# Experts two chunks at a time, with the normalisation on ScalarE and the bias on VectorE

**Trace summary.** The page is one execution under the profiler, slowest core; times in us unless marked ns, Lnnn a source line. Parts: engine busy times, 40 slices in busy tenths (PEclk is TensorE's granted clock), DMA queues, the critical chain, the costliest instruction groups (busy, mean ns, idle before and its releaser), DMA issues.

```text
span 3138.2 us, 34088 instructions
## 1 busy us (share of the span) xinstructions
PE 2791.8 (89%) x10096; PEld 1645.3 (52%) x10096; DVE 1800.8 (57%) x4146; ACT 1603.0 (51%) x2793; POOL 433.2 (14%) x456
## 2 busy tenths in 40 slices
PE   4899899898999898998989898998989898986998
PEld 3455555555555555555555554555555554544666
DVE  4566565656566565656565655656565656643443
ACT  2465555565555555555655555555556555551111
POOL 1010010202020100102020201002020202013555
PEclk9999999999999999999999999999999999995555
DMA  9100000100000000000000000000010101001111
GB/s 178 31 13 5 3 18 0 21 0 17 3 14 4 10 6 1 16 0 16 0 13 3 13 4 8 8 0 15 0 16 0 12 3 12 4 6 49 60 57 28
DMA packets 60769, 52.47 MB, mean 17 GB/s; under 512 B 12620, under 2 KB 53389, under 8 KB 60545
## 3 DMA queue, kind: packets, MB, share of 16 engines
q1 hardware_dynamic: 47106, 34.81, 4.8%
q0 software_dynamic: 13568, 16.80, 3.8%
HBM read 24.51 MB, written 38.34 MB: 20 GB/s over the span
## 4 chain that ended last, share of the span: by engine, by line
PE 70%; DVE 12%; ACT 11%; issue 6%; SPq 1%; POOL 0%; DMA 0%; DVEq 0%; POOLq 0%; ACTq 0%
PE bank L457 25%; PE bank L531 11%; PE bank L503 7%; PE bank L545 4%; PE bank L498 4%; PE bank L572 4%; PE bank L657 3%; PE bank L564 3%; ACT sq L724 3%; PE bank L487 2%; PE bank L655 2%; ACT rs L732 2%; ACT rs L729 2%; DVE n L1035 2%; PE bank L649 2%
## 5 line engine op out<-in xcount | busy, mean ns | idle before, releaser
L531 PE MATMUL bank<-hid,w2s 128*128 128x512 f32 x1024 | 485.7, 593 | 0.0
L1363 POOL DMA_INDIRECT slot_rows<-row,slot x128 | 130.1, 1016 | 2471.7 <-DVE slot L1230 2435.9
L710 ACT ACTIVATE hid<-bank,zb 128x512 f32<-128x512 f32 x512 | 336.7, 683 | 123.0 <-PE bank L457 121.0
L503 PE MATMUL bank<-sq,mean_all 128*128 128x512 f32 x576 | 317.9, 634 | 87.3 <-ACT sq L724 86.7
L531 PEld LDWEIGHTS bank<-hid,w2s 128*128 128x128 f32 x1024 | 191.9, 189 | 157.0 <-issue 121.6
L457 PE MATMUL bank<-n_hi,up_hi 128*128 128x512 f32 x512 | 239.6, 468 | 38.8 <-DVE n_hi L1040 36.7
L729 ACT ACTIVATE rs<-bank,eps_tower 128x512 f32<-128x512 f32 x256 | 175.7, 686 | 174.7 <-PE bank L503 172.6
L1035 DVE SCALAR_TENSOR_TENSOR n<-bank,zmix,rs 128x512 f32<-128x512 f32 x128 | 95.7, 748 | 254.3 <-ACT rs L732 251.9
L693 ACT ACTIVATE ek<-bank,zcol 128x512 f32<-128x512 f32 x128 | 88.0, 687 | 280.5 <-PE bank L457 280.5
L457 PE MATMUL bank<-n_hi,up_lo 128*128 128x512 f32 x512 | 218.2, 426 | 0.0
L503 PEld LDWEIGHTS bank<-sq,mean_all 128*128 128x128 f32 x576 | 92.6, 190 | 238.0 <-ACT sq L724 228.6
(11 more groups left out here) (289 smaller groups left out, 5770.9 us busy)
## 6 DMA issues: line engine op xcount, KB each, us to landing
slot_rows<-void_row SPq DMA_DIRECT2D x16, 660.0 KB, 14.1
out_rows<-plain SPq DMA_DIRECT2D x32, 256.0 KB, 2.3
w1s<-slot_rows SPq DMA_DIRECT2D x8, 660.0 KB, 4.0
xin<-slot_rows SPq DMA_DIRECT2D x8, 660.0 KB, 4.0
out_rows<-hid,idp POOLq DMA_INDIRECT x160
rows<-in_emb,idx POOLq DMA_INDIRECT x136, 3.9
slot_rows<-row,slot POOLq DMA_INDIRECT x128, 2.2
w1s<-in_w SPq DMA_DIRECT2D x1, 1024.0 KB, 9.0
```

Source lines behind the costliest of these rows:

```text
L503: pe.matmul(banks[s][b][:], mean_all[:], sq[s][:], start=True, stop=True).then_inc(s_var[s], 1)
L531: mm = pe.matmul(banks[s][3][:], w2s[:, l, j, :], hid[s][:, j, :], start=False, stop=j == FB - 1)
L710: act.activation(hid[s][:, j, :], banks[s][b][:], ACT.Relu, bias=zb1[:, l, j:j + 1]) \
L1363: pool.indirect_dma_start(slots_dram, bass.IndirectOffsetOnAxis(ap=slot[s][:, q:q + 1], axis=0), row[s][:, q, :], None, bounds_check=E * S ...
```

**Starting point.**

| what | before |
|---|---|
| median of 3 runs | 3140.56 us (3139.67 to 3142.74) |
| span of the profiled execution | 3138.2 us |
| TensorE busy | 2791.8 us (89%) |
| VectorE busy | 1800.8 us (57%) |
| ScalarE busy | 1603.0 us (51%) |
| GpSimd busy | 433.2 us (14%) |
| load of the first expert's rows on the chain, start and length | 2864.47, 4.04 us |
| bias matmuls (L657) on the chain at one place of successive loop passes | 2903.78, 2936.73, 2969.77 us |

**Task.**

```python
def ffn(x, switch_w, switch_b, expert_w, expert_b):     # x = layernorm(h)
    xf = x.reshape(N, D)                                # N = 16384, D = 128, E = 16
    probs = softmax(xf @ switch_w.T + switch_b)
    route_probs, routes = max(probs), argmax(probs)
    pos = ...                                           # place of the token in its expert's list
    keep = pos < capacity                               # int(1.2 * N / E) = 1228
    buf = zeros((E, capacity, D)).at[routes, pos].set(xf)
    y = einsum('ecd,efd->ecf', buf, expert_w) + expert_b[:, None, :]
    out = where(keep, y[routes, pos], xf) * route_probs
out = h + ffn(layernorm(h))
```

**Patch.** The expert loop takes two chunks as one batch, and four experts in one loop body. ScalarE does the normalisation as `x * r + (-m * r)`, for which the row's column `D` now holds `-m * r` in place of the mean; it evicts two transposed chunks in one instruction. The biases are loaded to all 128 partitions; VectorE writes `bias * p + x` to the output buffer ahead of the product, and then adds `product * p`. The bias matmul goes. GpSimd waits once for two chunks, and the scatter's limit is put into a register once, ahead of the loop.

```diff
-        ebs = sbuf("ebs", [1, E, D])
+        ebs = sbuf("ebs", [P, E, D])
...
+        BATCHES = 2 * CHUNKS
...
-                for dst, src in ((ews[:], ew), (ebs[:], eb)):
+                for dst, src in ((ews[:], ew), (ebs[:], eb.rearrange("a e d -> (a e d)").partition_broadcast(P).rearrange("p (e d) -> p e d", d=D))):
...
-                    sp.wait_ge(f_o, e2 * (2 * CHUNKS) + (b + 1) * CHUNKS + 4)
+                    sp.wait_ge(f_o, e2 * (2 * CHUNKS) + (b + 1) * CHUNKS + 8)
...
-            def expert_chunk(e, c, cc):
-                pe.wait_ge(f_xf, e * CHUNKS + c + 1)
-                pe.transpose(ftr[cc % 4][:, 0:P], xfn[cc % 4][:, 0:P], ident[:]).then_inc(f_tr, 1)
-            def expert_product(e, c, cc):
-                pe.wait_ge(f_xT, e * CHUNKS + c + 1)
-                pe.wait_ge(f_o, e * CHUNKS + c + 1)
-                o = fyb[cc % 4][:, 0:P]
-                pe.matmul(o, xfT[cc % 4][:, 0:P], ews[:, bass.ds(e, 1), :].rearrange("p a d -> p (a d)"),
-                          start=True, stop=False)
-                pe.matmul(o, ones_r[:], ebs[0:1, bass.ds(e, 1), :].rearrange("p a d -> p (a d)"),
-                          start=False, stop=True).then_inc(f_y, 1)
+            def expert_turn(e4, i):
+                pe.wait_ge(f_xf, e4 * BATCHES + i + 1)
+                for c in range(2):
+                    mm = pe.transpose(ftr[i % 4][:, c * P:(c + 1) * P], xfn[i % 4][:, c * P:(c + 1) * P], ident[:])
+                mm.then_inc(f_tr, 1)
+            def expert_product(e4, i):
+                e = e4 * 4 + i // (CHUNKS // 2)
+                pe.wait_ge(f_xT, e4 * BATCHES + i + 1)
+                pe.wait_ge(f_o, e4 * (2 * BATCHES) + 2 * i + 2)
+                for c in range(2):
+                    o = fyb[i % 4][:, c * P:(c + 1) * P]
+                    mm = pe.matmul(o, xfT[i % 4][:, c * P:(c + 1) * P],
+                                   ews[:, bass.ds(e, 1), :].rearrange("p a d -> p (a d)"), start=True, stop=True)
+                mm.then_inc(f_y, 1)
...
+            with pe.Fori(0, E // 4) as e4:
+                for i in range(BATCHES + 1):
+                    if i < BATCHES:
+                        expert_turn(e4, i)
+                    if i >= 1:
+                        expert_product(e4, i - 1)
...
-            with act.Fori(0, E // 2) as e2:
-                for i in range(2 * CHUNKS):
-                    act.wait_ge(f_tr, e2 * (2 * CHUNKS) + i + 1)
-                    act.activation(xfT[i % 4][:, 0:P], ftr[i % 4][:, 0:P], ACT.Copy).then_inc(f_xT, 1)
+            def norm_batch(e4, i):
+                b, c = i // (CHUNKS // 2), 2 * (i % (CHUNKS // 2))
+                if c == 0:
+                    act.wait_ge(f_in[b % 2], e4 * 32 + (b // 2) * 16 + 16)
+                x_ = xin[b % 2]
+                for k in range(2):
+                    last = act.activation(xfn[i % 4][:, k * P:(k + 1) * P], x_[:, c + k, 0:D], ACT.Identity,
+                                          bias=x_[:, c + k, D:D + 1], scale=x_[:, c + k, D + 1:D + 2])
+                last.then_inc(f_xf, 1)
+            def evict_batch(e4, i):
+                act.wait_ge(f_tr, e4 * BATCHES + i + 1)
+                act.activation(xfT[i % 4][:, 0:2 * P], ftr[i % 4][:, 0:2 * P], ACT.Copy).then_inc(f_xT, 1)
+            with act.Fori(0, E // 4) as e4:
+                for i in range(BATCHES + 1):
+                    if i < BATCHES:
+                        norm_batch(e4, i)
+                    if i >= 1:
+                        evict_batch(e4, i - 1)
...
-                dve.tensor_copy(row[s][:, :, D], mv[s][:, :, 0]).then_inc(r_dve[s], 1)
+                dve.scalar_tensor_tensor(out=row[s][:, :, D], in0=row[s][:, :, D + 1], scalar=-1.0, in1=mv[s][:, :, 0],
+                                         op0=ALU.mult, op1=ALU.mult).then_inc(r_dve[s], 1)
...
+            def bias_batch(e4, i):
+                b, c = i // (CHUNKS // 2), 2 * (i % (CHUNKS // 2))
                 if c == 0:
...
+                    row_number(e4, b)
+                x_ = xin[b % 2]
+                for k in range(2):
+                    dve.scalar_tensor_tensor(out=yo[b % 2][:, c + k, :],
+                                             in0=ebs[:, bass.ds(e4 * 4 + b, 1), :].rearrange("p a d -> p (a d)"),
+                                             scalar=x_[:, c + k, D + 2:D + 3], in1=x_[:, c + k, 0:D],
+                                             op0=ALU.mult, op1=ALU.add).then_inc(f_bias, 1)
+            def finish_batch(e4, i):
...
+                dve.wait_ge(f_y, e4 * BATCHES + i + 1)
+                dve.wait_ge(f_bias, e4 * (2 * BATCHES) + 2 * i + 2)
+                for k in range(2):
+                    dve.scalar_tensor_tensor(out=yo[b % 2][:, c + k, :], in0=fyb[i % 4][:, k * P:(k + 1) * P],
+                                             scalar=x_[:, c + k, D + 2:D + 3], in1=yo[b % 2][:, c + k, :],
+                                             op0=ALU.mult, op1=ALU.add).then_inc(f_o, 1)
+            with dve.Fori(0, E // 4) as e4:
+                for i in range(BATCHES + 2):
+                    if i < BATCHES:
+                        bias_batch(e4, i)
+                    if i >= 2:
+                        finish_batch(e4, i - 2)
...
+            last_row = pool.to_reg(N - 1)
             with pool.Fori(0, E // 2) as e2:
                 for b in range(2):
                     for c in range(CHUNKS):
-                        wait_alone(pool, f_o, e2 * (2 * CHUNKS) + b * CHUNKS + c + 5)
+                        if c % 2 == 0:
+                            wait_alone(pool, f_o, e2 * (2 * CHUNKS) + b * CHUNKS + c + 10)
                         pool.indirect_dma_start(out, bass.IndirectOffsetOnAxis(ap=idp[b][:, c:c + 1], axis=0),
-                                                yo[b][:, c, :], None, bounds_check=N - 1, oob_is_err=False) \
+                                                yo[b][:, c, :], None, bounds_check=last_row, oob_is_err=False) \
                             .then_inc(f_out[b], 16)
```

More of the change, by code:

```diff
@@ L304, in build @@
         f_id = sem("f_id")
+        f_bias = sem("f_bias")
         f_out = [sem("f_out0"), sem("f_out1")]
@@ L644, in _ @@
             take_turns("pe", stage, None, PAIRS - 1)
-            def expert_chunk(e, c, cc):
-                pe.wait_ge(f_xf, e * CHUNKS + c + 1)
-                pe.transpose(ftr[cc % 4][:, 0:P], xfn[cc % 4][:, 0:P], ident[:]).then_inc(f_tr, 1)
-            def expert_product(e, c, cc):
-                pe.wait_ge(f_xT, e * CHUNKS + c + 1)
-                pe.wait_ge(f_o, e * CHUNKS + c + 1)
-                o = fyb[cc % 4][:, 0:P]
-                pe.matmul(o, xfT[cc % 4][:, 0:P], ews[:, bass.ds(e, 1), :].rearrange("p a d -> p (a d)"),
-                          start=True, stop=False)
-                pe.matmul(o, ones_r[:], ebs[0:1, bass.ds(e, 1), :].rearrange("p a d -> p (a d)"),
-                          start=False, stop=True).then_inc(f_y, 1)
+            def expert_turn(e4, i):
[12 more added lines that the diff above has]
+                mm.then_inc(f_y, 1)
             pe.wait_ge(load_e, 16 * 2)
[L661 to L664, removed]
+            with pe.Fori(0, E // 4) as e4:
+                for i in range(BATCHES + 1):
+                    if i < BATCHES:
+                        expert_turn(e4, i)
                     if i >= 1:
-                        expert_product(e2 * 2 + (i - 1) // CHUNKS, (i - 1) % CHUNKS, i - 1)
+                        expert_product(e4, i - 1)
         @block.scalar
@@ L1272, in _ @@
             take_turns("dve", stage, None, PAIRS - 1)
[L1275 to L1279, removed]
-                if c == 0:
[L1281 to L1300, removed]
+            dve.wait_ge(load_e, 16 * 2)
@@ new lines, in row_number @@
+            def row_number(e4, b):
+                dve.wait_ge(f_in[b % 2], e4 * 32 + (b // 2) * 16 + 16)
+                dve.wait_ge(f_free[b % 2], e4 * 2 + b // 2 + 1)
+                dve.tensor_copy(idp[b % 2][:], xin[b % 2][:, :, D + 3]).then_inc(f_id, 1)
+            def bias_batch(e4, i):
+                b, c = i // (CHUNKS // 2), 2 * (i % (CHUNKS // 2))
+                if c == 0:
+                    row_number(e4, b)
[5 more added lines that the diff above has]
+                                             op0=ALU.mult, op1=ALU.add).then_inc(f_bias, 1)
@@ L1354, in _ @@
                 pool.sem_inc(f_free[b], 1)
-            pool.sem_inc(f_o, 4)
+            pool.sem_inc(f_o, 8)
             pool.wait_ge(void_out, 16 * E)
```

**Outcome.** Faster: a run takes 1.7% less time than it did.

| what | before | after |
|---|---|---|
| median, runs side by side | 3141.4 us | 3086.55 us (3085.28 to 3090.7) |
| ratio | 1 | 0.9826, 95% interval 0.9812 to 0.984 |
| span of the profiled execution | 3138.2 us | 3083.1 us |
| start of the first and of the last of the experts' 160 scatters | 2872.81 and 3132.85 us | 2872.00 and 3077.71 us |
| mean distance of two scatters (difference / 159) | 1.635 us | 1.294 us |

The change took 55 us off. All but 0.8 us of it lies between the first and the last scatter of the expert stage: 260.04 us before, 205.71 us after. The first scatter starts 0.8 us earlier; the tower, which ends ahead of it, kept its time within 2 us.

A forecast was written before the change was run, and what follows sets the result against it. TensorE bounds the expert stage, then GpSimd's scatters: 160 chunks at 1.15 us are 184 us, plus some 16 make 200 where 270 pass, a gain of some 70. Predicted 3072 us, 8 times in 10 between 3050 and 3098.

The forecast's parts named there:

- TensorE bounds the stage: Expert stage, 160 chunks: TensorE busy 48.46 of 50 us, 1.55 us a chunk, 0.72 of it for the bias matmuls.
- the forecast had 0.83: Expert stage: TensorE's time a chunk without the bias matmuls, about 0.83 us.
- VectorE and ScalarE have room for what they get: Expert stage: after the trade of operations, VectorE takes about 0.7 us a chunk and ScalarE about 0.6.
- The scatters are the next bound: GpSimd in the expert stage: a scatter takes 0.98 us, one starts every 1.29; 1.15 us a chunk expected after the change.
- about half of the 0.30 us between two scatters: GpSimd's issue gap: about half goes with the register move ahead of each scatter, giving 1.15 us a chunk.
- the whole gap kept: GpSimd's scatters: the 0.30 us gap stays whole, and the gain is about 48 us in place of some 70.
- Some 16 us: Expert stage: filling the pipeline, GpSimd's loop seams and the last scatter's landing add some 16 us to 184.
- TensorE's clock does not recover: Expert stage: TensorE's granted clock, 0.50 before, is not expected to recover, as TensorE will be busy less.
- The other side: Expert stage: VectorE and ScalarE traffic or VectorE's in-order wait costs over 1.75 us a chunk, 3155 us; slower: chance 0.03.

**Why the prediction was right in kind and 15 us too low.**

The main cause of the measured outcome: the bias matmuls made TensorE the slowest engine of the expert stage, and without them GpSimd's 160 scatters are, each with 0.98 us of work and 0.30 us of issue. The distance of two scatters fell from 1.635 to 1.294 us on the mean, which is 54.3 of the span's 55.1 us. Three runs carry this. With the bias matmuls put back and all else left as changed, the kernel took 3141.97 us, ratio to before 1.0004 (0.9995 to 1.0014), TensorE busy 50.00 of 50 us. With the bias moved to VectorE and nothing else done, it took 3097.17 us, 42 of the 55 us gained. With every second scatter left out of the changed kernel, the stretch from the first to the last scatter fell from 205.7 to 106.8 us: the scatters, which in the changed kernel follow one another with no gap over 0.31 us, were what held it.

Point by point:

- *TensorE bounds the stage, and the bias matmuls are what it can lose.* Right. One chunk took it 1.55 us before; two chunks take it 1.28 us after, 0.64 a chunk where the forecast had 0.83. The time does not show that surplus, as TensorE is no longer the bound.
- *VectorE and ScalarE have room for what they get.* Right: with every second scatter left out, both do all their work in half of the time, at 40.83 and 40.11 us busy of 50.
- *The scatters are the next bound, at 1.29 us or less.* Right in kind. The forecast then let about half of the 0.30 us between two scatters go with the register move ahead of each, for 1.15 us a chunk. This is the term that failed. In the changed kernel no move is left and the gap is still 0.30 us; with the limit as a constant again the moves are back and the kernel takes 3086.93 us, where the changed one takes 3086.55. 160 x 0.14 us is 22 us. The case that the forecast itself named, the whole gap kept and about 48 us gained, was the nearer one: 55 us came.
- *Some 16 us for filling the pipeline, the seams of GpSimd's loop and the last scatter's landing.* Too much: from the landing of the first expert's rows (2866.92 us) to the end (3083.1) are 216.2 us, and 160 x 1.287 are 205.9 of them; about 10 remain. GpSimd's loop shows no seam. The 22 us of the gap, less these 6, less the 2 by which the first rows landed earlier than in the kernel before (there at 2868.51 us), make 14 us of the 14.5 that the forecast was too low. That the 16 were too many hid a part of the error, and that is luck.
- *TensorE's clock does not recover, as it will be busy less.* Wrong, without effect on the time: it was granted 0.50 before and 0.57 to 0.67 over the windows after, so part of the stage ran at 2.4 GHz, while TensorE's busy time nearly halved. Where it stayed at 0.50 (1.2 GHz), from 2992.6 to 3016.3 us, the scatters came every 1.29 us as elsewhere.
- *The other side: scatters slowed by VectorE, or VectorE's in-order wait for freed rows.* Neither came in size. VectorE does wait 104.3 us in 14 times for freed rows, but that is the scatters' own back pressure. Scatters do get longer beside VectorE's work, and the change mostly keeps away from it: 8 of 160 took over 1.02 us, against 46 where the bias alone had moved to VectorE, one chunk at a time and with the normalisation still there.

What the other parts are worth: the register nothing that could be measured. What the normalisation on ScalarE is worth goes by the form that it would have on VectorE, pairs of chunks kept. As tensor-scalar, the form that it had, the kernel took 3089.74 us, 3 us more than the changed one and not clear of the runs' spread, with 2.4 us lost in the scatters' pace. As scalar-tensor-tensor it took 3098.42 us, 12 more, of which 11.6 are the scatters' pace. So most of the 11 us between the bias moved alone (3097.17 us) and the whole change (3086.55) was not the move to ScalarE: with the bias and a tensor-scalar normalisation both on VectorE, taking pairs of chunks (with the register) already brought 3089.74 us: the stretch of the scatters was 208.1 us in place of 215.9, with 14 of them over 1.02 us in place of 46. Pairs of chunks alone were not tried; with the bias matmuls on TensorE, pairs and ScalarE's normalisation together brought nothing.

The traces show that scatters get longer only beside VectorE's work, up to 1.79 us in place of 0.98: of the scatters that start while VectorE is idle, 66 with the bias moved alone and 92 in the changed kernel, none takes over 1.02 us. They also show that they often do not: in the changed kernel, 60 of the 68 scatters that start beside VectorE's work stayed under it. That scatters can be held up by VectorE is known to the Trainium skill: "SBUF — State Buffer", section "SBUF: two separate sides", says that VectorE and GpSimd share a pair of ports as an exclusive lock, taken by VectorE's operations in a two-port mode or, against a GpSimd operation that reads SBUF, with two inputs in SBUF. Of the two-port mode it says that GpSimd then cannot write the descriptors of its transfers. The traces agree that VectorE's work can hold up a scatter; which operation held one up, and by which of these ways, no run here shows.

**What to carry to other kernels.**

When an engine's surplus is cut, the new pace is that of the next engine, and its pace is read where it was seen back to back, start to start: 1.287 us, not the 0.98 us that the profile counts as busy. A gap put down to issue is to be taken whole unless a trace shows it smaller; a register move that stands ahead of an operation on the queue may cost nothing. Where GpSimd's scatters are the bound, elementwise work on VectorE can cost time even where VectorE has room for it (2.4 and 11.6 us of scatter pace here, by the form of the operation), so look at the scatters' lengths and not at VectorE's busy share alone.

**What the runs showed of the hardware.**

- A scatter of 128 rows of 512 bytes takes GpSimd 0.982 us, with 0.30 us between two of them whether a register move stands ahead (160 moves, 59.3 us of idle time in sum) or not (59.1 us).
- Beside unbroken VectorE work some scatters grow, many of them in steps of about one VectorE operation: 1.25, 1.51, 1.79 us. Of the scatters that start while VectorE is idle none took over 1.02 us (92 in the changed kernel, 66 with the bias moved alone, 66 and 78 with the normalisation back on VectorE).
- TensorE was granted 0.50 (1.2 GHz) with 50.00 us busy of 50 while the bias matmuls, with one row of weights, were half of its products; without them and with every second scatter left out, it was granted 0.90 at 39.09 us busy of 50. In these two windows the one with less busy time had the higher clock.
